# A two-layer graph and mixture-of-experts kernel: routed results back by plain loads, the shared output bias moved into the routed ones, and two kinds of column sums in one PSUM bank

**Profile.** One profiled execution on the slowest core, in us unless ns is written; L12 is line 12 of the kernel. 1 busy time (PEld: TensorE's weight loads), 2 busy tenths in 40 slices (PEclk: granted clock), 3 DMA queues, 4 the chain that ended last, 5 costly groups with the idle time before them and its releaser, 6 DMA issues. The chain is left out here.

```text
span 1645.4 us, 22128 instructions
## 1 busy us (share of the span) xinstructions
PE 1402.3 (85%) x6742; PEld 878.0 (53%) x6742; DVE 936.3 (57%) x2647; ACT 652.9 (40%) x1107; POOL 557.8 (34%) x510
## 2 busy tenths in 40 slices
PE   5999999999999999996799993799999999177771
PEld 2344444445354544555687872366666666166661
DVE  6775857675767667763222222477777777333234
ACT  2454434444444334441344431455555554032220
POOL 1001112020202011122254546425645565455552
PEclk9999999999999999997899997899999999588775
DMA  9689888787868686753554543888888886154445
GB/s 300 257 314 350 327 316 290 275 315 260 329 228 320 223 332 237 268 175 142 188 178 169 175 160 63 244 286 307 304 305 299 297 303 192 51 165 146 139 130 192
DMA packets 116772, 392.94 MB, mean 239 GB/s; under 512 B 19901, under 2 KB 45541, under 8 KB 87234
## 3 DMA queue, kind: packets, MB, share of 16 engines
q1 hardware_dynamic: 70688, 325.61, 56.3%
q10 hardware_dynamic: 30274, 37.08, 6.5%
q0 software_dynamic: 15712, 29.05, 6.0%
HBM read 337.38 MB, written 59.51 MB: 241 GB/s over the span
## 5 line engine op out<-in xcount | busy, mean ns | idle before, releaser
L654 PE MATMUL agg<-m,xn 128*128 128x512 f32 (+1 forms) x800 | 404.2, 591 | 0.0
L1332 DVE TENSOR_TENSOR m<-s,ring 128x512 f32<-128x512 f32 (+1 forms) x400 | 268.7, 677 | 207.4 <-PE s L638 145.1
L959 ACT ACTIVATE mabs<-m 128x512 f32<-128x512 f32 (+1 forms) x400 | 243.5, 620 | 331.2 <-DVE m L1332 289.1
L1549 POOL DMA_INDIRECT y_scratch<-yo,ids x216 | 212.7, 985 | 213.6 <-DVE yo L1242 126.5
L638 PE MATMUL s<-ymov,ysta 128*128 128x512 f32 (+1 forms) x400 | 248.4, 625 | 35.1 <-DVE m L1332 17.7
L1540 POOL DMA_INDIRECT rows_scratch<-xrow,idx x160 | 188.1, 1175 | 176.6 <-DVE idx L1173 92.1
L750 PE MATMUL d<-wb,h 128*128 128x128 f32 x1296 | 180.3, 293 | 41.7 <-ACT h L987 40.1
L750 PEld LDWEIGHTS d<-wb,h 128*128 128x128 f32 x1296 | 173.2, 208 | 49.9 <-issue 25.8
L987 ACT ACTIVATE h<-u,wb 128x512 f32<-128x512 f32 x162 | 108.8, 688 | 221.1 <-PE u L737 138.2
L654 PEld LDWEIGHTS agg<-m,xn 128*128 128x128 f32 x800 | 153.8, 193 | 64.9 <-issue 43.3
L638 PEld LDWEIGHTS s<-ymov,ysta 128*128 128x128 f32 x400 | 76.6, 193 | 192.4 <-issue 97.5
(11 more groups left out here) (198 smaller groups left out, 1866.8 us busy)
## 6 DMA issues: line engine op xcount, KB each, us to landing
ring<-in_adj_in SPq DMA_DIRECT2D x180, 1024.0 KB
ring<-in_adj_out SPq DMA_DIRECT2D x30, 1024.0 KB
wb<-blob_scratch SPq DMA_DIRECT2D x27, 834.0 KB
rows_scratch<-yo ACTq DMA_DIRECT2D x81, 260.0 KB, 6.8
stage<-in_adj_out SPq DMA_DIRECT2D x19, 1024.0 KB
ring<-in_adj_in SPq DMA_DIRECT2D x20, 784.0 KB
xt<-rows_scratch SPq DMA_DIRECT2D x54, 260.0 KB
wb<-blob_scratch SPq DMA_DIRECT2D x27, 449.0 KB
```

The costliest lines, as they stand in the source:

```text
L654: pe.matmul(abank[:, 0:n], xn[:, b, :], m[:, b % M_BUFS, 0:n], start=b == 0, stop=b == NB - 1).then_inc(S["agg_blocks"], 1)
L959: act.activation(mabs[:, b % ABS_BUFS, 0:width(k)], m[:, b % M_BUFS, 0:width(k)], ACT.Abs).then_inc(abs_made, 1)
L1332: dve.tensor_tensor(m[:, s % M_BUFS, 0:width(k)], sbank[s % 2][:, 0:width(k)], slot_part(LOAD_AT[k, l, False][0], s % LB, width(k)), ALU.m ...
L1549: pool.indirect_dma_start(out=y_dram[layer], out_offset=bass.IndirectOffsetOnAxis(ap=ids[:, buf, q:q + 1], axis=0), in_=yo[:, buf, q, :], ...
```

**Old kernel.**

| | us |
|---|---|
| runs shown | 1639.7, 1645.84, 1653.99; median 1645.84 |
| the profiled execution | 1647.26 |
| its span, first to last instruction | 1645.4 |
| TensorE busy (PE) | 1402.3, 85% |
| VectorE busy | 936.3, 57% |
| ScalarE busy | 652.9, 40% |
| POOL busy | 557.8, 34% |
| mean granted clock of TensorE | 0.932 |

**Task.**

```python
def gnn0(input, A, h0, y):                    # layer 0, graph
    adj = A * (y @ y.T)
    adj = adj / jnp.maximum(jnp.sum(jnp.abs(adj), axis=1, keepdims=True), EPS)
    return 0.9 * (adj @ input) + 0.1 * h0
def ffn0(x, ...):                             # layer 0, experts
    shared = gelu(x @ W1s + b1s) @ W2s + b2s
    # the two largest router weights, divided by their sum, are the mask
    h = gelu(jnp.einsum('bsd,edf->bsef', x, W1p) + b1p)
    priv = jnp.einsum('bsef,efd->bsed', h, W2p) + b2p
    return shared + jnp.einsum('bsed,bse->bsd', priv, mask)
def gnn1(x, adj, edge, weight, bias):         # layer 1, graph; edge is adj
    nn = adj @ x
    ne = jnp.einsum('ij,ji->i', adj, edge)[:, None]
    return jnp.concatenate((x, nn, ne), axis=1) @ weight + bias
# layer 1, experts: 8 experts, two of them per node, no shared one
x = x + gnn0(layernorm(x), adj, h0, y)
x = x + ffn0(layernorm(x))
x = x + gnn1(layernorm(x), adj, adj)
x = x + ffn1(layernorm(x))
```

**Modification.** Three edits. (1) The accumulating transfers of POOL are gone. SP loads each chunk's two copies by one plain load of 512 KB into `y_back`, four buffers that lie over the expert weights `wb`, after the loads of the tiles and before `z_load(0, 5)`; VectorE adds both copies to `xres` ahead of the statistics (`back_add`). From the fifth on, a load waits until VectorE has added the chunk four before it. (2) `b2s` is added to each row of `b2p` once (`b2sum`), and `shared_down` has no bias matmuls. (3) The matrix of ones becomes `picks`: its weights of 32 columns hold one column of ones, the first for `add_abs` and the second for `add_cols`, so both add into `dbank[1]`, in different rows of each strip. One copy of the bank and one set of four matmuls against two selector columns (`groups`) then give both sums. `add_abs` of the last four blocks moves behind `add_cols` of these, as it ends the bank's accumulation.

```diff
+    y_back = over("y_back", [P, YIN_BUFS, 2, CW], F32, "wb")
...
+    pick = [picks[:, 31 - c:63 - c] for c in range(2)]
...
         for t in range(TILES):
             load_tile(t)
+        for i in range(YO_BUFS):
+            sp.wait_ge(y_scattered[i], 16 * TB * tile_count(i, TILES))
+        sp.wait_ge(yb_made, TILES)
+        for j in range(CH):
+            wait(sp, back_chain, 4 * (j - YIN_BUFS) + 2)
+            load_back(sp, y_back[:, j % YIN_BUFS], 0, j, yback_landed[j % YIN_BUFS])
         for l in range(5, LOADS):
             z_load(0, l)
...
             if hb == 0:
                 wait(pe, ffn_added, j)
-                for t in range(TB):
-                    pe.matmul(dbank[0][:, t * P:(t + 1) * P], ones_row, b2rows[0:1, 0, :], start=t == 0, stop=False,
-                              skip_group_check=True)
...
+            pe.wait_ge(b2_summed, 1)
+            pe.transpose(ubank[0][0:E, 0:P], b2sum[:], ident[:])
...
                     l = s // GROUPS - 1
-                    add_abs(k, l)
+                    if l < LOADS - 1:
+                        add_abs(k, l)
                     if l in PAIRS[k] and l != k:
                         add_cols(k, l)
+                    if l == LOADS - 1:
+                        add_abs(k, l)
...
                     for t in range(TB):
-                        last = pe.matmul(misc[:, t:t + 1], absum[:, t * P:(t + 1) * P], groups[:],
+                        last = pe.matmul(misc[:, 2 * t:2 * t + 2], absum[:, t * P:(t + 1) * P], groups[:],
                                          start=True, stop=True)
                     last.then_inc(rowsum_made, 1)
-                    if j:
-                        pe.wait_ge(cols_copied, j)
-                        for t in range(TB):
-                            last = pe.matmul(misc[:, TB + t:TB + t + 1], edge_cols[:, t * P:(t + 1) * P], groups[:],
-                                             start=True, stop=True)
-                        last.then_inc(cols_turned, 1)
...
-                last = pe.matmul(ubank[1][32 * i:32 * i + 32, 0:width(k)], ones[:, 0:32], slot_part(slot, i, width(k)),
-                                 start=l == columns[0], stop=l == columns[-1])
+                last = pe.matmul(dbank[1][32 * i:32 * i + 32, 0:width(k)], pick[1], slot_part(slot, i, width(k)),
+                                 start=False, stop=False)
...
                 if mid and s == 1:
-                    wait(act, abs_added, k * (NB // GROUPS))
+                    act.wait_ge(abs_added, k * (NB // GROUPS))
+                    wait(act, cols_added, cols_done(j, CH))
                     wait(act, rowsum_made, j)
                     act.copy(absum[:], dbank[1][:]).then_inc(abs_copied, 1)
-                    if j:
-                        act.wait_ge(cols_added, cols_done(j, CH))
-                        act.wait_ge(up_split, 1)
-                        wait(act, cols_turned, j - 1)
-                        act.copy(edge_cols[:], ubank[1][:]).then_inc(cols_copied, 1)
...
-        def back_stats(c):
-
-            dve.wait_ge(yback_added[c % YIN_BUFS][1], 16 * (c // YIN_BUFS + 1))
+        def back_add(c):
+
+            xs = xres[:, c * TB:(c + 1) * TB, :]
+            dve.wait_ge(yback_landed[c % YIN_BUFS], 16 * (c // YIN_BUFS + 1))
+            dve.wait_ge(ffn_added, CH)
+            for i in range(2):
+                if i:
+                    dve.wait_ge(back_chain, 4 * c + 1)
+                dve.tensor_tensor(xs, xs, y_back[:, c % YIN_BUFS, i, :].rearrange("p (t d) -> p t d", t=TB), ALU.add
+                                  ).then_inc(back_chain, 1)
+            dve.wait_ge(back_chain, 4 * c + 2)
             norm_stats(lambda t: xres[:, c * TB + t, :], back_chain)
...
-        def add_back(j, c):
-
-            pool.dma_start(xres[:, j * TB:(j + 1) * TB, :].rearrange("p t d -> p (t d)"),
-                           y_dram[0].rearrange("(c p b) d -> c p (b d)", c=2, p=P)[c, :, j * TB * D:(j + 1) * TB * D],
-                           accum_op=ALU.add).then_inc(yback_added[j % YIN_BUFS][c], 16)
...
```

More of the change, by code:

```diff
@@ L207, in bass_two_layer_gnn_moe_kernel @@
     b2z = sb("b2z", [P, E])
-    b2rows = sb("b2rows", [1 + E, 2, D])
+    b2sum = sb("b2sum", [P, E])
+    b2rows = sb("b2rows", [E, 2, D])
     wr = sb("wr", [P, 2, E])
@@ L311, in bass_two_layer_gnn_moe_kernel @@
     y_scattered = [sem(f"y_scattered{i}") for i in range(YO_BUFS)]
-    yback_added = [[sem(f"yback_added{i}_{c}") for c in range(2)] for i in range(YIN_BUFS)]
+    yback_landed = [sem(f"yback_landed{i}") for i in range(YIN_BUFS)]
     back_shift = sem("back_shift")
@@ L594, in shared_down @@
                 last = pe.matmul(dbank[0][:, t * P:(t + 1) * P], h[:, n, t * P:(t + 1) * P], ws2[:, hb, :],
-                                 start=False, stop=hb == HID[0] - 1, skip_group_check=True)
+                                 start=hb == 0 and t == 0, stop=hb == HID[0] - 1, skip_group_check=True)
             last.then_inc(ffn_down, 1)
@@ L681, in a_iteration @@
                     wait(pe, rl_chain, 3 * j + 1)
-                    wait(pe, cols_made, j)
+                    wait(pe, cols_made, j + 1)
                     wait(pe, S["aggf_made"], j + 1)
@@ L696, in add_abs @@
                 wait(pe, abs_copied, k)
+                pe.wait_ge(consts_set, 1)
             for i in range(GROUPS):
-                last = pe.matmul(dbank[1][32 * i:32 * i + 32, 0:width(k)], ones[:, 0:32],
+                last = pe.matmul(dbank[1][32 * i:32 * i + 32, 0:width(k)], pick[0],
                                  mabs[:, (g * GROUPS + i) % ABS_BUFS, 0:width(k)],
@@ L868, in store_rest @@
             if e == E:
-                row = b2_dram[1:1 + E, 0, :] if layer == 0 else b2_dram[0:E, 1, :]
                 act.dma_start(blob_dram[layer][:, :, 3 * hid * D:(3 * hid + 1) * D],
-                              row.unsqueeze(1).to_broadcast([E, P, D])).then_inc(rest_written, 16)
+                              b2_dram[:, layer, :].unsqueeze(1).to_broadcast([E, P, D])).then_inc(rest_written, 16)
             elif i == hid:
@@ L1324, in a_iteration @@
                     up_low(1 + E + s - 22)
+                if k == 1 and s == 0:
+                    dve.wait_ge(small_landed, 16 * 7)
+                    dve.tensor_scalar(b2sum[:], b2[:, 1:], b2[:, 0:1], None, ALU.add).then_inc(b2_summed, 1)
+                if k == 0 and s == 30:
+                    dve.wait_ge(consts_set, 1)
+                    dve.tensor_reduce(groups[:], ident[:].rearrange("p (g c) -> p c g", c=32)[:, 0:2, :], AX.X, ALU.add
+                                      ).then_inc(groups_made, 1)
                 if agg and s < NB:
@@ L1352, in a_iteration @@
                     wait(dve, rowsum_made, j + 1)
-                    wait(dve, cols_turned, j)
-                    dve.tensor_scalar(rl[:], misc[:, 0:TB], L1_EPS, None, ALU.max).then_inc(rl_chain, 1)
+                    dve.tensor_scalar(rl[:], misc[:, 0:2 * TB].rearrange("p (t c) -> p t c", c=2)[:, :, 0], L1_EPS, None, ALU.max).then_inc(rl_chain, 1)
                     wait(dve, rl_chain, 3 * j + 1)
@@ L1358, in a_iteration @@
                     dve.tensor_scalar(rinv[:], rinv[:], 1.0 - ALPHA, None, ALU.mult).then_inc(rl_chain, 1)
-                    if j:
-                        dve.tensor_copy(redge[:, j * TB:(j + 1) * TB], misc[:, TB:2 * TB]).then_inc(cols_made, 1)
+                    sums = misc[:, 0:2 * TB].rearrange("p (t c) -> p t c", c=2)
+                    dve.tensor_copy(redge[:, j * TB:(j + 1) * TB], sums[:, :, 1]).then_inc(cols_made, 1)
                 if mid and s == at["residual"]:
```

62 lines of the change are left out of this document (20 added, 42 removed).

**Outcome.** New time over old: 0.9754, so faster.

| | before | after |
|---|---|---|
| median of 10 runs each, us | 1646.13 | 1606.43 |
| lowest and highest | 1639.7, 1656.41 | 1600.32, 1617.29 |
| span of the profiled execution | 1645.4 | 1606.0 |
| TensorE busy | 1402.3 | 1369.0 |
| mean granted clock | 0.932 | 0.939 |

The ratio after to before is 0.9754 (95% interval 0.9726 to 0.9782), so the change makes the kernel 36 to 45 us faster. Both intervals hold 36 to 39 us.

What follows compares the result with a forecast made beforehand. TensorE's queue was taken to bound both graph layers, transfers the turn between them. 17.5 + 16 = 33.5 us off 1647.3 gives 1613.8, less 1.4 for the median about 1613; span 1608 to 1619 (0.62), range 1604 to 1629.

Steps and rivals of the forecast that it cites:

- Plain loads: Turn to the second graph layer: last scatter to second chunk's first matmul 52.2 us against 69.3; gain taken 16 us.
- the microsecond taken off for late adjacency loads: At the turn, adjacency loads queued behind SP's new waits fit only narrowly; 1 us of loss taken, bounds 0 and 6.
- Shared bias: First graph layer: removing the shared expert's bias matmuls frees 1.09 us in each of eight chunks, 11.1 us with the tail.
- Column turn: First graph layer: TensorE loses the second turn of four matmuls, 0.89 us in eight chunks plus 0.96 at the end, 8.1 us.
- The first stage: First graph layer: bias and turn free 19.2 us of TensorE's queue; 17.5 taken, bounds 9.6 and 25.
- waits on the mask near 15 us: Sign for the first graph layer: TensorE's waits for VectorE's masking product stay near the 15.6 us read before.
- The tail: End of the first graph layer: two bias sets at 1.2 us each and one column turn at 0.96 us saved.
- Freed time lost to VectorE: Rival: half of TensorE's freed time in the first stage becomes waits for VectorE; 8 us less gain, 1621; chance 0.13.
- Late adjacency loads: Rival: at the turn adjacency loads come later and transfers pace the chunks; 16 us lost, 1629 to 1630; chance 0.10.
- Low clock through the chunk: Rival: second layer's first chunk stays at low clock, 70 us instead of 36.8, 1646, no change; chance 0.03.
- Lost overlap in one bank: Rival: column-strip matmuls stop overlapping in the shared bank, 45 sets at 2.5 us more, 1726; chance 0.04.
- More than forecast: Rival: the waits at chunk starts shrink as well, 1604; chance 0.08.

Runs made afterwards that it cites:

- i_both: Changed kernel with four one-row bias matmuls per chunk and the second set of four one-column matmuls put back; 1629.99 us, ratio 0.9908.
- a_accum: Changed kernel with POOL's twenty accumulating transfers back in place of SP's plain loads and VectorE's additions; 1622.24 us, ratio 0.9874.
- j_loads_only: Kernel before the change with only the plain loads and VectorE additions put in; 1630.23 us, ratio 0.9926.
- c_bias128: Changed kernel with four bias matmuls put back in `shared_down`, with 128 rows instead of one; 1607.40 us, ratio 0.9782.
- g_copy: Changed kernel with ScalarE's second copy of a bank per chunk put back, TensorE's next sums waiting for it; 1605.23 us, ratio 0.9744.

**Why the prediction was right, and where not.**

**What bounds the kernel.** Right: work that left TensorE's queue in the first layer came back as time (i_both), and at the turn the transfers were the limit (a_accum, j_loads_only).

**Plain loads: taken 16, measured 17.8.** The chain was right term by term: from scatter to load 2.13 us (2.2 forecast), from load to first addition 4.03 (4.7), from there to the shift 6.17 (6.2), normalization and start 1.95 (1.65), the chunk with the copy 37.19 (36.8 + 0.65). The mis-sized terms are the landing, 0.6 us quicker, and the microsecond taken off for late adjacency loads, which didn't come: the chunk's 80 instructions run without a wait. As forecast, TensorE and not VectorE paces the stage, with VectorE's turns 3.75 us apart (3.7). One reading of the rows was wrong: the clock before was not 1.00 "from 1035 on". Behind a longer wait it was at 0.50 again, from 1047.2 to 1054.0, and the next piece took 6.14 us for 8 instructions:

```profile
1049.09 6.14 PE L786 MATMUL agg<-ring,xn 128*128 128x512 f32 x8 [6.12 <-ACT xn L999]
```

This agrees with the rule that was weighed there, HAM oscillation (the Trainium skill, TensorE: Matmul & The Clock Gate). After the change no pieces with waits between them were left, and the clock was 1.00 from 1004 to 1037.

**Shared bias: 1.09 per chunk, measured 1.27.** The step that failed is "from 307.64 to 308.73, where the next line starts". A set with another number of rows also slows the matmuls next to it; the rows of c_bias128 show these without it. The sum also gave the set no price for the clock, which fell behind it in 3 of 8 chunks of the trace of before. The Trainium skill (TensorE: Matmul & The Clock Gate, Why this matters for your kernels) says that a single matmul of 32 rows takes the same time as one of 128; no run here has 32, and with one row the set cost 0.38 us more than with 128.

**Column turn: 0.89, measured 0.89** (2.56 us from the aggregation ahead of it to the next product, 1.67 after). Right, and so were the zeros for the copy (g_copy), the bank (i_both) and the 45 sets of column sums (0.97 us in the median, before and after).

**The first stage: 17.5 with the tail taken, measured 22.4 by itself.** Eight chunks at 2.2 us are 17.6, where 15.8 were worked out for them. The rest is a term that the sum did not have: five falls of the clock in the trace of before against one after, 13.6 us less at the lower level, 6.8 us. Three of the five, 5.1 us, are the ones at the one-row matmuls. TensorE's idle time in it grew by 0.4 us in all (21.3 to 21.6). 17.6 + 6.8 - 0.4 is 24.0, against 23.6 between the first and the last copy (658.7 and 635.1). So the sign that was named, 15 to 19 us, was missed, and so was the other, waits on the mask near 15 us: 18.0. A row that tells of it was there: the clock of 0.99 up to 700 us was taken as full speed.

**The tail: 3.4 us counted (1.2 + 1.2 + 0.96).** In the profiled pair it gave nothing, 37.9 us from the last copy of the aggregate to the last `shared_down` in both, as the clock was lower after. Over seven traces the means differ by 2.2, less than their spread. This miss and the falls of the clock go opposite ways, which by luck kept the total near the forecast.

**The rivals.** Freed time lost to VectorE: refuted, 2.4 us of waits; TensorE's idle time between those copies is 20.3 to 21.8 us in the three traces with the queue of before and 17.9 to 25.6 in the six with that of after. Late adjacency loads: refuted. Low clock through the chunk: refuted. Lost overlap in one bank: refuted. "More than forecast", at 1604 and 0.08, is nearest to what came, but for another reason than the one it named: the waits did not shrink, the clock fell less often.

**What to carry to other kernels.**

Where an engine is busy 94% of a stretch, price what leaves its queue from the start of the instruction ahead to the start of the one two behind, with and without it, since a matmul of another shape also slows its neighbours. Read the granted clock of a stretch in steps of 2 us before calling 0.99 full: four falls fewer were worth 7 us. Sort such falls by what the engine did ahead of them: here the mean over a trace hid that those without idle time all stood at one group of thin matmuls. Where TensorE waits in short pieces at the lower clock, a removal may give nothing, and matmuls that nothing reads, put into its waits, gave 2.5 to 7.8 us there against the four traces without them.

**What was not expected of the hardware.**

The granted clock fell to half in the midst of stretches in which TensorE was busy all the time, and in 14 traces it did so only at sets of four matmuls of one row: behind 11 of 40 such sets, and behind none of 16 with 128 rows. The Trainium skill (TensorE: Matmul & The Clock Gate, A second HAM failure mode: psum-queue depth-cycling) tells of a clock that goes up and down where TensorE idles briefly between groups of matmuls. The 16 falls behind idle time agree with it; the 11 others show 2.00 us busy of 2.00 ahead. What sets these off in a one-row set stays open.
